# Node-block sums of the first edge stage kept in two PSUM banks by parity of the block number

**Profiler page.** How to read it: one execution, slowest core, us unless ns; L and a number is a source line. 1 busy time by engine, 2 the same in 40 slices (tenths; PEclk the granted TensorE clock), 3 DMA queues, 4 the chain that set the end, 5 groups by cost and what they waited for, 6 DMA issues and landing times. The chain is left out here.

```text
span 2485.7 us, 43366 instructions
## 1 busy us (share of the span) xinstructions
PE 1988.1 (80%) x11608; PEld 1724.8 (69%) x11609; DVE 1853.8 (75%) x3444; ACT 849.6 (34%) x1520; POOL 1105.5 (44%) x1036
## 2 busy tenths in 40 slices
PE   4699999999999969999857777777777777651698
PEld 3588888888888759999846555555555555441698
DVE  4599999999998565655564788878788788677564
ACT  2566666666664424443301111111111111010343
POOL 0477777777775460000010766556555566030200
PEclk8899999999999979999969899989899999775799
DMA  3333333333332020000022755555455555010100
GB/s 98 110 102 102 101 101 103 101 101 101 101 103 77 1 85 1 1 0 0 1 102 103 200 157 157 150 143 152 134 141 143 146 148 158 16 53 3 37 22 32
DMA packets 104787, 222.97 MB, mean 90 GB/s; under 512 B 19803, under 2 KB 58727, under 8 KB 104551
## 3 DMA queue, kind: packets, MB, share of 16 engines
q0 software_dynamic: 56320, 173.07, 24.6%
q1 hardware_dynamic: 48358, 48.68, 6.3%
HBM read 205.29 MB, written 16.38 MB: 89 GB/s over the span
## 5 line engine op out<-in xcount | busy, mean ns | idle before, releaser
L1395 POOL DMA_INDIRECT a_rows<-kv_table,a_idx x440 | 466.8, 1061 | 373.1 <-PE a_agg L1471 156.7
L312 POOL DMA_INDIRECT e_rows<-h_table,e_idx x440 | 518.0, 1177 | 196.4 <-issue 125.3
L1462 PE MATMUL a_q<-q,a_spread 128*128 x880 | 267.4, 456 | 114.7 <-ACT a_spread L1438 110.0
L1462 PEld LDWEIGHTS a_q<-q,a_spread 128*128 128x128 f32 x880 | 187.8, 224 | 161.6 <-issue 133.6
L571 PE MATMUL e_w<-w2h,e_hidl 128*128 128x256 f32 x880 | 233.9, 288 | 39.6 <-DVE e_msg L661 36.8
L1471 PE MATMUL a_agg<-a_rows,x 128*128 128x264 f32 x880 | 237.6, 417 | 22.2 <-DVE a_rows L1528 22.2
L1438 ACT COPY a_spread<-a_hotT 128x512 f32<-128x512 f32 x110 | 64.5, 586 | 499.1 <-PE a_hotT L1486 499.1
L572 PE MATMUL e_w<-w2l,e_hidh 128*128 128x256 f32 x880 | 228.3, 282 | 0.0
L1471 PEld LDWEIGHTS a_agg<-a_rows,x 128*128 128x128 f32 x880 | 183.2, 210 | 63.6 <-DVE a_rows L1528 20.8
L571 PEld LDWEIGHTS e_w<-w2h,e_hidl 128*128 128x128 f32 x880 | 166.4, 189 | 73.9 <-issue 64.1
L583 PE MATMUL e_agg<-e_msg,e_hot 128*128 128x256 f32 x880 | 207.9, 379 | 0.0
(11 more groups left out here) (342 smaller groups left out, 5053.1 us busy)
## 6 DMA issues: line engine op xcount, KB each, us to landing
e_ea<-in_eaT SPq DMA_DIRECT2D x220, 64.0 KB
e_rows<-h_table,e_idx POOLq DMA_INDIRECT x440
a_rows<-kv_table,a_idx POOLq DMA_INDIRECT x440, 3.7
kv_table<-q_kv SPq DMA_DIRECT2D x25, 256.0 KB, 2.0
m_stage<-in_m_w SPq DMA_DIRECT2D x16, 256.0 KB, 2.7
x<-in_x SPq DMA_DIRECT2D x1, 3200.0 KB, 13.5
h_table<-n_h SPq DMA_DIRECT2D x5, 640.0 KB, 3.3
x_table<-x SPq DMA_DIRECT2D x1, 3200.0 KB, 13.9
```

The costliest lines, as they stand in the source:

```text
L312: c.nc.gpsimd.indirect_dma_start(out=rows[:, g.slot4, j, :], out_offset=None, in_=table, in_offset=bass.IndirectOffsetOnAxis(ap=idx[:, g.s ...
L1395: nc.gpsimd.indirect_dma_start(out=rows[:, g.slot * IG + j, 0:2 * D], out_offset=None, in_=c.kv_dram, in_offset=bass.IndirectOffsetOnAxis( ...
L1462: last = mm(qp[g.pair][:, j * D:(j + 1) * D], spread[:, g.pair, j, :], window(c.q, wins[j // CT]), start=True, stop=True)
```

**Old kernel.**

| what | value |
|---|---|
| time, median of 3 runs | 2497.32 us (2496.55 to 2497.95) |
| the profiled execution's own time | 2487.49 us |
| span of the profiled execution | 2485.7 us |
| mean granted TensorE clock | 0.916 |
| TensorE matmul busy (whole span) | 1988.1 us (80%) |
| VectorE busy | 1853.8 us (75%) |
| ScalarE busy | 849.6 us (34%) |
| GpSimd busy | 1105.5 us (44%) |

**Computes.**

```python
C = 0.25 * (jnp.cos((e_ji - COSINE_OFFSET) * pi / (CUTOFF - COSINE_OFFSET)) + 1.0)
W = ssp(e_ji_basis @ fw1.T + fb1) @ fw2.T + fb2
W = W * C[:, None]
h = x @ w1.T
src, dst = (ji_pairs[0], ji_pairs[1])
msg = h[src] * W
agg = jax.ops.segment_sum(msg, dst, num_segments=x.shape[0])
```

**Patch.** In the first edge stage one PSUM tile of two banks replaces the two alternating tiles. The products of an item are accumulated (no start flag) in the bank that its block number's parity names. After each item ScalarE copies the 256 columns of that bank over the block's sums in SBUF and writes zeros into the other bank. VectorE no longer adds to `agg` in this stage. TensorE takes the two items of a group apart: the first at the head of its step, ahead of the next `e_z`, the second at the end. The table holds, per group, the sum of the two items' block numbers; one load and two shifts give both numbers, in the attention stage too. The core of the diff:

```diff
@@ -197,7 +197,7 @@
                 link(v.tensor_tensor(w_all[:, :], iota_i[:, :], t_all[:, :], ALU.subtract))
                 link(v.tensor_scalar(w_all[:, :], w_all[:, :], 0.0, float(NW - 1), ALU.max, ALU.min))
                 v.tensor_copy(c.t_row[:, :], t_all[0:1, :]).then_inc(s_pick, 1)
-                v.tensor_copy(c.w_row[:, :], w_all[0:1, :]).then_inc(s_pick, 1)
+                v.tensor_tensor(c.g_row[:, :], w_all[0:1, 0:NI:JG], w_all[0:1, 1:NI:JG], ALU.add).then_inc(s_pick, 1)
                 for k in range(RC):
                     v.tensor_scalar(pick[:, k, :], t_all[0:RT, :], tcol[:, k:k + 1], None, ALU.is_equal).then_inc(s_pick, 1)
                 link(v.tensor_scalar(w128[:, :], w_all[:, :], float(P), None, ALU.mult))
@@ -322,6 +322,13 @@
 def item_values(eng, g, row, most):
 
     return [eng.value_load(row[0:1, bass.ds(g.n * JG + j, 1)], min_val=0, max_val=most) for j in range(JG)]
+
+
+def item_windows(eng, c, n):
+
+
+    both = eng.value_load(c.g_row[0:1, bass.ds(n, 1)], min_val=0, max_val=2 * (NW - 1))
+    return both >> 1, (both + 1) >> 1
 
 
 def window(t, n):
@@ -504,9 +511,13 @@
         hot = c.sb("e1_hot", [P, 2, IG, P], F32, s)
         zp = [c.ps(f"e1_z{p}", [P, KC * W2], F32, s) for p in range(2)]
         wp = c.ps("e1_w", [P, IG * D], F32, s)
-        ap = [c.ps(f"e1_agg{p}", [P, JG * D], F32, s) for p in range(2)]
+        ap = c.ps("e1_agg", [P, 2, 512], F32, s)
+        zero = c.sb("e1_zero", [P, D], F32, s)
         s_next = c.sem("e1_nextweights")
         s_cst, s_zero = c.sem("e1_constants"), c.sem("e1_zeroed")
+        flat = lambda t: t.rearrange("p a d -> p (a d)")
+        bank = lambda w: flat(ap[:, bass.ds(w & 1, 1), 0:D])
+        other = lambda w: flat(ap[:, bass.ds((w + 1) & 1, 1), 0:D])
         s_ea = [c.sem(f"e1_ea{p}") for p in range(2)]
         s_rows = [c.sem(f"e1_rows{p}") for p in range(4)]
         s_idx, s_ag, s_pg, s_dg = c.sem("e1_idx"), c.sem("e1_agate"), c.sem("e1_pgate"), c.sem("e1_dgate")
@@ -535,6 +546,8 @@
 
             @block.gpsimd
             def _(pool):
+                nc.gpsimd.memset(zero[:, :], 0.0).then_inc(s_zero, 1)
+                pool.wait_ge(s_zero, 1)
                 nc.gpsimd.memset(eab[GA:P, :, :].bitcast(F32), 1.0 / 32).then_inc(s_cst, 1)
                 pool.wait_ge(s_cst, 1)
 
@@ -548,8 +561,21 @@
             def _(pe):
                 mm = nc.tensor.matmul
                 pe.wait_ge(s_cst, 1)
-
-                def step(at):
+                pe.wait_ge(s_zero, 3)
+
+                def add_item(g, j, wins):
+
+                    need(pe, None, (s_msg, g.n + 1), (s_acc, g.n * JG + j), own=True)
+                    for half in range(CT):
+                        t = j * CT + half
+                        last = mm(bank(wins[j]), hot[:, g.slot, t, :], msg[:, g.slot, t, :], start=False, stop=False, skip_group_check=True)
+                    last.then_inc(s_agg, 1)
+
+                def step(at):
+                    a = at(0)
+                    if real(a):
+                        sums = item_windows(pe, c, a.n)
+                        add_item(a, 0, sums)
                     g = at(4)
                     if real(g):
 
@@ -574,14 +600,8 @@
                             for k in range(KC):
                                 last = mm(w, hidh[:, g.slot, cols[k]], w2h[:, k, :], start=False, stop=(k == KC - 1))
                         last.then_inc(s_w, 1)
-                    g = at(0)
-                    if real(g):
-
-                        need(pe, None, (s_msg, g.n + 1), (s_acc, (g.n - 1) * JG), own=True)
-                        for j in range(IG):
-                            h, half = divmod(j, CT)
-                            last = mm(ap[g.slot][:, h * D:(h + 1) * D], hot[:, g.slot, j, :], msg[:, g.slot, j, :], start=(half == 0), stop=(half == CT - 1))
-                        last.then_inc(s_agg, 1)
+                    if real(a):
+                        add_item(a, 1, sums)
                 rounds(pe, step, 4, 0)
 
             @block.scalar
@@ -589,8 +609,21 @@
 
                 act.preload_act_table_set("natural_log_exp_and_others")
                 act.wait_ge(s_cst, 1)
-
-                def step(at):
+                act.wait_ge(s_zero, 1)
+                for p in range(2):
+                    nc.scalar.copy(ap[:, p, 0:D], zero[:, :]).then_inc(s_zero, 1)
+
+                def keep(a, j, wins):
+
+                    need(act, s_ag, (s_agg, a.n * JG + j + 1))
+                    nc.scalar.copy(flat(c.sums[:, bass.ds(wins[j], 1), 0:D]), bank(wins[j]))
+                    nc.scalar.copy(other(wins[j]), zero[:, :]).then_inc(s_acc, 1)
+
+                def step(at):
+                    a = at(0)
+                    if real(a):
+                        wins = item_windows(act, c, a.n)
+                        keep(a, 0, wins)
                     g = at(4)
                     if real(g):
 
@@ -612,35 +645,26 @@
 
                         need(act, s_ag, (s_hid, g.n + 1), (s_w, g.n - 1))
                         nc.scalar.copy(hidh[:, g.slot, :], hid[:, g.slot, :]).then_inc(s_hh, 1)
+                    if real(a):
+                        keep(a, 1, wins)
                 rounds(act, step, 6, 0)
 
             @block.vector
             def _(dve):
                 v = nc.vector
                 low = lambda to, x, h: v.tensor_tensor(to, x, h.bitcast(F32), ALU.subtract)
-                v.memset(c.agg[:, :, 0:D], 0.0).then_inc(s_zero, 1)
 
                 def one_hot(g):
                     if real(g):
 
-                        need(dve, s_dg, (s_agg, g.n - 1))
+                        need(dve, s_dg, (s_agg, (g.n - 1) * JG))
                         for j in range(IG):
                             i = g.n * IG + j
                             v.scalar_tensor_tensor(hot[:, g.slot, j, :], c.iota_n[:, :], c.dst_rel[:, bass.ds(i, 1)],
                                                    c.coef[:, bass.ds(i, 1)].broadcast_to([P, P]), ALU.is_equal, ALU.mult)
 
                 def step(at):
-                    g = at(-1)
-                    if real(g):
-                        wins = item_values(dve, g, c.w_row, NW - 1)
...
@@ -1456,7 +1480,7 @@
                     g = at(1)
                     if real(g):
 
-                        wins = item_values(pe, g, c.w_row, NW - 1)
+                        wins = item_windows(pe, c, g.n)
                         need(pe, None, (s_sp, g.n + 1), (s_pr, g.n - 1), own=True)
                         for j in range(IG):
                             last = mm(qp[g.pair][:, j * D:(j + 1) * D], spread[:, g.pair, j, :], window(c.q, wins[j // CT]), start=True, stop=True)
@@ -1515,10 +1539,10 @@
                     a = at(-LAG - 1)
                     if real(a):
 
-                        wins = item_values(dve, a, c.w_row, NW - 1)
+                        wins = item_windows(dve, c, a.n)
                         for j in range(JG):
                             need(dve, s_dg, (s_agg, a.n * JG + j + 1), (s_acc, a.n * JG + j), *([(s_rs, 2 * a.chunk + 2)] if a.place == 0 else []))
-                            to = window(c.agg, wins[j])
+                            to = window(c.sums, wins[j])
                             v.tensor_tensor(to, to, ap[j][:, 0:DM], ALU.add).then_inc(s_acc, 1)
                     m = at(-LAG)
                     if real(m):
...
@@ -1837,13 +1861,15 @@
             c.u_b2 = c.sb("u_b2", [P, KC], F32, first_gnn)
             c.u_bias = c.sb("u_bias", [P, D], F32, first_gnn)
             phase(source_features)
-            c.agg = c.sb("agg", [P, NW, D + H], F32, first_gnn)
+            c.sums = c.sb("sums", [P, NW + 1, D + H], F32, first_gnn)
+            c.agg = c.sums[:, 0:NW, :]
             phase(edges_first)
             phase(nodes_first)
         phase(experts, True)
```

More of the change, by code:

```diff
@@ L59 @@
 SP_CAP = 80.0
-assert NW % GT == 0 and RT * RC == NT and NI % JG == 0 and RT <= P
+assert JG == 2 and NW % GT == 0 and RT * RC == NT and NI % JG == 0 and RT <= P
 class Core:
@@ L133, in prepare @@
     c.t_row = c.sb("t_row", [1, NI], I32)
-    c.w_row = c.sb("w_row", [1, NI], I32)
+    c.g_row = c.sb("g_row", [1, NIG], I32)
     with ExitStack() as s:
@@ L632, in step @@
                 def step(at):
-                    g = at(-1)
-                    if real(g):
-                        wins = item_values(dve, g, c.w_row, NW - 1)
[L636 to L643, removed]
+                    one_hot(at(1))
                     h = at(3)
@@ L1529, in step @@
                     if i.place == 2 and closed(ch):
-                        w = dve.value_load(c.w_row[0:1, bass.ds(ch * (CH // CT), 1)], min_val=0, max_val=NW - 1)
+                        w, _ = item_windows(dve, c, ch * (CH // IG))
                         need(dve, s_dg, (s_gr, ch + 1), (s_acc, (i.n - LAG) * JG))
@@ L1845, in build_program @@
         with ExitStack() as attention:
-            c.agg = c.sb("agg2", [P, NW, D + H], F32, attention)
```

(4 more changed lines are left out.)

**After the run.** Change in run time: +14.9%.

The kernel became slower: 2869.31 us median (2864.41 to 2876.87, 8 runs) against 2497.64 us (2492.72 to 2501.74, 8 runs); the ratio is 1.1494 with a 95% interval from 1.1477 to 1.1512. The forecast was 2725 us, 2665 to 2800.

A forecast was written before the change was run, and what follows sets the result against it. The prediction took a loop through TensorE, ScalarE and VectorE, closing once a group at 8.65 us, to bound the edge stage: 2.25 us more in some 108 groups, +243 us, attention about -15, giving 2725 us, range 2665 to 2800.

The forecast's parts named there:

- Direction and loop: First edge stage: e_z now waits for e_msg, so the three-engine loop closes every group; +243 us; chance of slower 0.93.
- first item 0.8, e_z and hand-over 1.4: TensorE's part of the new edge-stage loop: first item's sums 0.8 us, then e_z and the hand-over 1.4 us.
- 8.65 us a group: Forecast length of the new edge-stage loop, closing once a group; 2.25 us more in each of some 108 groups.
- the clock might fall: TensorE may be granted less than 1.00 in the edge stage; nothing added to the middle, but the top widened.
- five terms: Edge-stage loop: first item 0.8, e_z and hand-over 1.4, first softplus pass 1.0, to e_msg's end 5.3, then 0.1 us.
- the other three terms: Edge-stage loop: first item 0.8, e_z and hand-over 1.4, second softplus pass's start to e_msg's end 5.3 us.
- ScalarE's copies and clears are hidden: Edge stage: ScalarE's copy and clear between the two items close a shorter loop, about 7.4 us, so they are hidden.
- the lighter VectorE: Edge stage: VectorE loses two 0.41 us adds and a table load; in the strongest faster case this brings -40 us.
- The attention edges: Attention stage: one of two table loads a group saved on VectorE and TensorE; perhaps 0.15 us a group, about -15 us.

**Why the prediction missed.**

**The main cause of the outcome is the order of work, not the banks.** The change puts the sums of a group's first item, which need the messages that VectorE makes (`e_msg`), at the head of TensorE's step, ahead of the filter network's first product (`e_z`). With that reordering alone in the old kernel, adds on VectorE and all, it took 2890.01 us against 2498.97. With the first product put ahead again in the changed kernel, and ScalarE's first copy and clear moved behind its attribute copies, it took 2499.47 us.

**Direction and loop: right.** The prediction said that the old order let one loop through three engines (messages, first product, softplus, rounded copies, messages again) span two groups, 12.8 us for two, since e_z did not wait for the last e_msg, and that the new order closes it in one. The profile after shows this chain: TensorE waits 2.56 us a group for e_msg, VectorE 4.9 us for ScalarE's attribute copy, and the period rose from 6.41 to 10.06 us.

**The step that failed: "first item 0.8, e_z and hand-over 1.4", part of a sum of 8.65 us a group.** Both terms were read in a stage where TensorE's clock was granted at 1.00. In the new order TensorE stands idle ahead of exactly these products, nearly 3 us in a typical turn, and in about three of four turns they are executed at 0.50, the 1.2 GHz level; in one such turn, 10.65 us long, they took 1.5 and 2.2 us, and the products behind them, which are off the loop, ran at the full level. In every fourth turn or so the same products ran at 1.00, took 0.78 and 1.40 us, and the turn lasted 9.06 to 9.12. With 18 useless products a group put into the idle time the granted clock returned to 1.00, the period fell from 10.06 to 8.95 us and the kernel from 2869 to 2748.74 us: 1.11 us a group or about 121 us was the clock. The prediction saw that the clock might fall and gave it nothing in the middle; it judged it by TensorE's share of busy time over the whole stage, where the question was what stands directly behind the wait on the loop. The Trainium skill shows the same pattern in another kernel (TensorE: Matmul & The Clock Gate, section "HAM oscillation — how this bites in real kernels"): a wait that comes back every round, with each burst behind it at the lower clock; this trace agrees, at 0.50, in about three of four turns.

**A second, smaller miss in the same sum:** at the full clock the loop took 8.95 us on average, not 8.65, about 33 us over 109 groups. The prediction's five terms add up to 8.6, not 8.65, and a settled turn at the full clock takes 9.06. From the end of e_msg to the first item it took 0.43 to 0.45 us where the prediction had 0.1, and from the first softplus pass to the second 1.14, not 1.0; the other three terms came out as forecast (0.77, 1.40 and 5.31). In the old kernel with only the order changed, whose products have fixed destinations, the first of these was 0.13 us (e_msg ended at 409.62, the item began at 409.75). Without ScalarE's copies and clears and the wait for them, and otherwise as changed, it was 0.34 us on average, so about 0.1 goes with that wait. The rest may be the table load or the destination computed from the block number; no run takes them apart.

**ScalarE's copies and clears are hidden: right.** Without them, and without the wait for them, the changed kernel took 2862.62 us, 7 us less. This holds for the slow order only. With e_z ahead again, TensorE waits 0.45 us a group for the clear, and the edge stage is 25 us longer than before, although two adds a group have gone from VectorE; whether that wait is the reason was not tested. So the lighter VectorE brought nothing that could be seen in either order.

**The attention edges: right in sign, a little small.** Forecast −15 us for one table load less a group, measured −23.6 us (768.2 to 744.6). All four kernels with one load took 742.6 to 745.4 us there, the two with two loads 768.2 and 773.1. VectorE's idle time on issue ahead of its adds fell from 0.60 us a group (33.1 over 55) to 0.37 (21.6 over 58).

The sum of the rows: +277 us for the loop at the full clock (8.95 − 6.41 over 109 groups), +121 for the clock, −24 in attention, which is +374; the spans differ by 381, and the cause of the last 7 us, which fall mainly between the two stages, stays open.

**What to carry to other kernels.**

Before moving work to the head of an engine's step, ask what it waits for, and whether what stood there before ran ahead of that wait: a loop that spans two groups can close in one, and here the two adds saved a group on VectorE did not begin to pay for it. Where the new order makes TensorE wait in every turn, reckon with the lower clock for the products directly behind the wait, even where the mean busy share of the stage (75% here) looks safe. Busy time taken from an engine counts only as far as that engine's work stands on the loop.

**What was not expected of the hardware.**

TensorE was busy 75% of the edge stage after the change (150.65 of 200 us) and its clock averaged 0.83, yet not evenly: in one turn 0.50 over the 3.2 us behind the wait and 1.00 over the next 3.4, and about every fourth turn 1.00 behind the wait too. So one kernel had turns of 9.06 us and of 10.43 to 10.79 us in the same stage, by the clock alone as far as the trace shows. And extra work made the kernel faster: 18 products a group, 2.50 us of TensorE's time, took 121 us off.
